# A graph-attention layer with residual and layer norm: the aggregation with the features as the stationary operand, in groups of 1024 rows

## What was changed

- A group is 1024 destination rows instead of 512 (eight groups), and adj rows are laid out so that a partition holds four consecutive rows. A mask activation reads its 128 x 4096 elements in order and writes them in runs of 128 bytes; before, 128 x 2048 elements were read with a stride of 64 elements in the innermost of the loops. There are half as many.
- The numerator instruction covers 128 x 1024, the word transpose 128 x 1024 words.
- `whv` of a source tile is now stationary (128 x 128) and the numerators are streamed, 512 columns a matmul, two matmuls a source tile, into two PSUM banks. The sums so come out with features on the partitions.
- ScalarE copies the sums to SBUF, and TensorE turns them back by a matmul with a constant matrix `turn`. The column of ones takes the place of the 128th feature: the columns of W are stored less their mean (which layer norm takes out again), and `turn` gives the 128th feature as minus the sum of the others.
- The self loop is ORed into the transposed mask words with a constant `eye`, 16 times in all; the load of the diagonal, `self_num` and the multiply-add on the sums are gone from the normal path.
- The ring of numerators has five tiles of 1024 columns. rho of a group is loaded by a ring of two. Stores and rho go through GpSimd's queue.
- Hardware loops are unrolled.

```diff
+    G = H * K
...
-    NG = RT // G
-    H = 2
-    CH = Q * G * H * S
-    CQ = CH // Q
-    CT = CH // P
-    NC = N // CH
-    PAIR = 2 * CT
...
+    MB = 2
     MT = 2
+    PR = 5
     TR = 2
-    PR = 8
     XT = 4
     WB = 2
...
-    adj_rows = adj_dram.rearrange("(n b a h r) j -> r n h (b a) j", **nodes)
...
+    adj_rows = adj_dram.rearrange("(n b h rk) j -> n h rk b j", b=Q, h=H, rk=P)
...
-        acc = [[ctx.enter_context(nc.psum_tensor(f"acc{h}{a}", [P, 512], fp32)) for a in range(G)] for h in range(H)]
...
+        mask_words = mask_sb.rearrange("p m h (i k) -> p m h i k", k=K)
+        mask_bytes = [mask_t[:, k, :].bitcast(u8).rearrange("p (i k) -> p i k", k=K) for k in range(MT)]
+        eye_bytes = eye[:, :, :].bitcast(u8).rearrange("p k (i l) -> p k i l", l=K)
+        acc = [ctx.enter_context(nc.psum_tensor(f"acc{p}", [P, 2, HF], fp32)) for p in range(2)]
+        turned = ctx.enter_context(nc.psum_tensor("turned", [P, 4, HF], fp32))
+        turned_tiles = turned.rearrange("p b (u c) -> p b u c", u=2)
+        tr = [turned[:, k, :] for k in range(TR)]
...
+        def load_adj(queue, s, quadrants):
+            g, c, h = s // (NC * H), s // H % NC, s % H
+            for b in quadrants:
+                queue.dma_start(adj_sb[quadrant(b), s % AR, :, :],
+                                adj_rows[g, h, :, :, c * GR + b * CQ:c * GR + (b + 1) * CQ]
+                                ).then_inc(adj_in[s % AR], 16)
         block = ctx.enter_context(nc.Block())
...
-            def mask(slot, w, rows=slice(0, Q * G)):
-                bits = adj_sb[:, slot, :, :].bitcast(i32).rearrange("p m (a h r) -> p h m r a", a=G, h=H)[:, w]
-                words = mask_sb[:, (slot * H + w) % MR, :].rearrange("p (m r a) -> p m r a", r=S, a=G)
-                return nc.scalar.activation(words[:, rows, :, :], bits[:, rows, :, :], ACT.Relu, scale=MASK_SCALE)
...
+            def mask(s):
+                c, h = s // H, s % H
+                act.wait_ge(adj_in[s % AR], 16 * Q * (s // AR + 1))
+                if c >= MB:
+                    act.wait_ge(mask_t_ready, (c - MB + 1) * H)
+                bits = adj_sb[:, s % AR, :, :].bitcast(i32).rearrange("p m (l w) -> p m l w", l=H)
+                words = mask_sb[:, c % MB, :, h * (HF * K):(h + 1) * (HF * K)].rearrange("p l (m w) -> p m l w", w=P)
+                nc.scalar.activation(words, bits, ACT.Relu, scale=MASK_SCALE).then_inc(mask_ready, 1)
+                load_next(s + AR - 1)
+            for t in range(NX):
+                act.wait_ge(xt_psum, t + 1)
+                if t >= XT:
+                    act.wait_ge(wh_psum, (t - XT + 1) * (K // WB))
+                nc.scalar.copy(xt[:, t % XT, :], tr[t % TR]).then_inc(xt_ready, 1)
+                if t % K == K - 1 and t // K < AR - 1:
+                    load_next(t // K)
...
+            def take_sums(g):
+                act.wait_ge(acc_ready, g + 1)
+                if g > 0:
+                    act.wait_ge(turned_ready, g * (G // 2))
+                nc.scalar.copy(ht[:, 0:HF], acc[g % 2][:, 0, :]).then_inc(ht_ready, 1)
+                act.wait_ge(pt_used, (g + 1) * RT)
+                nc.scalar.copy(ht[:, HF:GR], acc[g % 2][:, 1, :]).then_inc(ht_ready, 1)
...
-            def transpose_mask(g, p, w, first):
-                dve.wait_ge(mask_ready, g * WG + p * (2 * H) + (w + 1))
-                if not (first and w < MT):
-                    dve.wait_ge(pt_ready, g * RT + p * PAIR + (w - MT + 1) * G)
-                nc.vector.transpose(mask_t[:, w % MT, :].rearrange("p (a b i) -> p b a i", a=G, b=Q),
-                                    mask_sb[:, w % MR, :].bitcast(u32).rearrange("p (b a r) -> p b a r", a=G, b=Q)
-                                    ).then_inc(mask_t_ready, 1)
             nc.vector.memset(rho_col[:, RT:P], 0.0)
...
-            def numerators(g, p, k, first, final=False):
-                if k % G == 0:
...
-                from_psum = first and p == 0 and k == 0
-                nc.vector.scalar_tensor_tensor(
-                    out=pt[:, k % PR, :], in0=rho_ps[:, :] if from_psum else rho[:, bass.ds(g * GR, GR)],
-                    scalar=q[:, bass.ds(p * PAIR + k, 1)], in1=mask_bytes[k // G % MT][:, :, k % G],
-                    op0=ALU.max, op1=ALU.min).then_inc(pt_ready, 1)
-                if from_psum:
-                    nc.vector.tensor_copy(rho[:, 0:GR], rho_ps[:, :]).then_inc(rho_ready, 1)
-                    dve.wait_ge(rho_ready, 1)
-            def take_sums(g, h):
-                for a in range(G):
-                    dve.wait_ge(acc_ready, g * G + (a + 1))
-                    nc.vector.scalar_tensor_tensor(
-                        out=num[:, a, :], in0=whv[:, bass.ds(g * G + a, 1), 0:DE].rearrange("p t d -> p (t d)"),
-                        scalar=self_num[:, bass.ds(g * G + a, 1)], in1=acc[h][a][:, 0:DE],
-                        op0=ALU.mult, op1=ALU.add).then_inc(acc_taken, 1)
...
+            def transpose_mask(w):
+                g, c, h = w // (NC * H), w // H % NC, w % H
+                dve.wait_ge(mask_ready, (w // H + 1) * H)
+                if w >= MT:
+                    dve.wait_ge(pt_ready, (w - MT + 1) * K)
+                nc.vector.transpose(mask_t[:, w % MT, :], mask_sb[:, w // H % MB, h, :].bitcast(u32)
+                                    ).then_inc(mask_t_ready, 1)
+                if c == g:
+                    rows = mask_t[:, w % MT, h * HF:(h + 1) * HF]
+                    dve.wait_ge(mask_t_ready, w + 1)
+                    if g == 0 and h == 0:
+                        dve.wait_ge(eye_ready, 1)
+                    nc.vector.tensor_tensor(rows, rows, eye.rearrange("p k i -> p (k i)"),
+                                            ALU.bitwise_or).then_inc(diag_ready, 1)
+            def numerators(n):
+                g, t, w, k = n // RT, n % RT, n // K, n % K
+                if k == 0:
+                    dve.wait_ge(mask_t_ready, w + 1)
+                    if w // H % NC == g:
+                        dve.wait_ge(diag_ready, g * H + w % H + 1)
+                if t == 0:
+                    if g == 0:
+                        dve.wait_ge(rho_first, 1)
+                        dve.wait_ge(q_ready, 1)
+                    else:
+                        dve.wait_ge(rho_in[g % 2], 16 * ((g + 1) // 2 if g % 2 else g // 2))
+                if n >= PR:
+                    dve.wait_ge(pt_used, n - PR + 1)
+                elif n < XT // 2:
+                    dve.wait_ge(wh_psum, FIRST)
+                nc.vector.scalar_tensor_tensor(out=pt[:, n % PR, :], in0=rho[:, g % 2, :], scalar=q[:, t:t + 1],
+                                               in1=mask_bytes[w % MT][:, :, k], op0=ALU.max, op1=ALU.min
+                                               ).then_inc(pt_ready, 1)
+            def clear_denominators(g):
+                dve.wait_ge(turned_ready, (g + 1) * (G // 2))
+                nc.vector.tensor_scalar(den.rearrange("p (b u) -> p b u", u=2), turned_tiles[:, :, :, D], TINY, None,
+                                        ALU.max).then_inc(den_ready, 1)
...
+            def add_residual(g):
+                dve.wait_ge(rden_ready, g + 1)
+                if g > 0:
+                    dve.wait_ge(o_ready, g)
+                for a in range(G):
+                    last = nc.vector.scalar_tensor_tensor(out=y[:, a, :], in0=turned_tiles[:, a // 2, a % 2, 0:D],
+                                                          scalar=rden[:, a:a + 1], in1=x_sb[:, g, a, :],
+                                                          op0=ALU.mult, op1=ALU.add)
+                last.then_inc(y_ready, 1)
...
-            def pair(g, h, p, first, last, scaled=False):
-                for k in range(PAIR):
-                    if scaled and k % VC == 0:
-                        pe.wait_ge(whv_ready, p * (PAIR // VC) + (k // VC + 1))
...
-                            if not isinstance(g, int) or g >= H:
...
-                        if last and k == PAIR - 1:
-                            mm.then_inc(acc_ready, 1)
-                        elif a == G - 1:
-                            mm.then_inc(pt_used, 1)
+            pe.wait_ge(a_in, 32)
+            nc.tensor.matmul(acc[0][:, 1, 0:2], wt[:, :], a_sb[:, :], start=True, stop=True).then_inc(wa_psum, 1)
+            pe.wait_ge(wext_ready, 2)
+            for t in range(NX):
...
+            def aggregate(n):
+                g, t = n // RT, n % RT
+                if g == 0 and t % VC == 0:
+                    pe.wait_ge(whv_ready, t // VC + 1)
+                if t == 0 and g > 1:
+                    pe.wait_ge(ht_ready, (g - 1) * 2)
+                if t == 0 and g == 1:
+                    pe.wait_ge(wh_taken, FIRST)
+                pe.wait_ge(pt_ready, n + 1)
+                first = nc.tensor.matmul(acc[g % 2][:, 0, :], whv[:, t, 0:D], pt[:, n % PR, 0:HF],
+                                         start=t == 0, stop=t == RT - 1)
+                if t == RT - 1:
```

(122 more changed lines are left out.)

492 lines of the change are left out of this document (189 added, 303 removed).

## What the kernel has to compute

```python
def _L0_gnn_ref(x, adj, W, a):
    Wh = x @ W
    e_src = Wh @ a[:d_out]
    e_dst = Wh @ a[d_out:]
    e = jax.nn.leaky_relu(e_src[:, None] + e_dst[None, :], NEG_SLOPE)
    mask = (adj > 0) | jnp.eye(N, dtype=bool)
    e = jnp.where(mask, e, NEG_INF)
    alpha = jax.nn.softmax(e, axis=1)
    return alpha @ Wh

x = _layernorm(x + _L0_gnn_ref(x, adj, L0_gnn_W, L0_gnn_a), axis=-1)
```

## Where the time went without the edit

| what | value |
|---|---|
| time, median of 3 runs | 1067.93 us (1067.46 to 1068.06) |
| span of the profiled execution | 1068.0 us |
| TensorE busy | 982.0 us (92%) |
| ScalarE busy | 999.6 us (94%) |
| VectorE busy | 936.5 us (88%) |
| GpSimd busy | 85.8 us (8%) |
| moved by DMA | 281.32 MB, mean 263 GB/s |
| chain of waits that ended last | PE 50%, ACT 17%, issue 16%, DVE 6%, DMA 4% |

### Its profile

The page is one execution under the profiler, slowest core; times in us unless marked ns, Lnnn a source line. Parts: engine busy times, 40 slices in busy tenths (PEclk is TensorE's granted clock), DMA queues, the critical chain, the costliest instruction groups (busy, mean ns, idle before and its releaser), DMA issues.

```text
span 1068.0 us, 25243 instructions
## 1 busy us (share of the span) xinstructions
PE 982.0 (92%) x8392; PEld 972.8 (91%) x8392; DVE 936.5 (88%) x1591; ACT 999.6 (94%) x357; POOL 85.8 (8%) x94
## 2 busy tenths in 40 slices
PE   7388979899999999999999999999898998999896
PEld 7288969899999989989899999989898998999896
DVE  3398979899898989899898989989898998989795
ACT  3478999999999999999999999999999999999990
POOL 4084000000000000000000000000000000000000
PEclk9789989999999999999999999999999998999998
DMA  9999999999999999999999999999999999999930
GB/s 208 220 209 231 332 260 295 285 256 303 236 323 257 303 285 268 305 239 317 256 300 275 275 306 240 307 255 305 271 279 303 241 310 246 318 260 286 292 68 12
DMA packets 290176, 281.32 MB, mean 263 GB/s; under 512 B 11296, under 2 KB 287968, under 8 KB 290144
## 3 DMA queue, kind: packets, MB, share of 16 engines
q1 hardware_dynamic: 153152, 145.55, 55.9%
q10 hardware_dynamic: 135584, 134.30, 49.7%
q0 software_dynamic: 1408, 1.08, 0.6%
HBM read 276.66 MB, written 4.23 MB: 263 GB/s over the span
## 4 chain that ended last, share of the span: by engine, by line
PE 50%; ACT 17%; issue 16%; DVE 6%; DMA 4%; ACTq 3%; SPq 2%; DVEq 1%; POOL 0%; POOLq 0%
PE acc L782 50%; ACT mask_sb L387 16%; DMA adj_sb<-in_adj_dram 4%; DVE pt L543 4%; ACTq L232 3%; SPq L261 2%; DVE mask_t L486 1%; DVE num L555 0%; ACT std L416 0%; DVE rstd L579 0%; ACT o_sb L423 0%; DVEq L622 0%; DVEq L537 0%; DVE stats L569 0%; ACT pt L373 0%
## 5 line engine op out<-in xcount | busy, mean ns | idle before, releaser
L782 PE MATMUL acc<-whv,pt 128*128 128x129 f32 (+1 forms) x8192 | 953.2, 280 | 54.8 <-DVE pt L543 47.2
L782 PEld LDWEIGHTS acc<-whv,pt 128*128 128x128 f32 x8192 | 946.1, 197 | 62.2 <-issue 50.9
L387 ACT ACTIVATE mask_sb<-adj_sb 128x2048 uint8<-128x2048 int32 (+1 forms) x258 | 967.5, 3993 | 13.3 <-DMA adj_sb<-in_adj_dram 11.8
L543 DVE SCALAR_TENSOR_TENSOR pt<-rho,q,mask_t 128x512 f32<-128x512 uint8 (+1 forms) x1023 | 733.3, 766 | 18.1 <-issue 6.4
L486 DVE STREAM_TRANSPOSE mask_t<-mask_sb 128x512 uint32<-128x512 uint32 x256 | 179.9, 703 | 7.4 <-ACT mask_sb L387 7.2
L348 POOL TENSOR_TENSOR y<-num,rden 128x512 f32<-128x512 f32 x15 | 15.6, 1040 | 862.7 <-DVE rden L564 862.7
L579 DVE RECIPROCAL rstd<-std 128x4 f32<-128x4 f32 x16 | 2.8, 178 | 59.6 <-ACT std L416 59.6
L500 DVE COPY whv<-acc 128x260 f32 x32 | 13.7, 429 | 26.0 <-PE acc L754 25.7
L373 ACT COPY pt<-acc 128x512 f32<-128x512 f32 x16 | 9.4, 586 | 27.4 <-PE acc L743 13.8
L754 PE MATMUL acc<-w_ext,pt 128*128 128x130 f32 x128 | 19.4, 300 | 12.3 <-ACT pt L373 12.3
L754 PEld LDWEIGHTS acc<-w_ext,pt 128*128 128x128 f32 x128 | 17.7, 214 | 12.9 <-ACT pt L373 12.9
(11 more groups left out here) (44 smaller groups left out, 24.0 us busy)
## 6 DMA issues: line engine op xcount, KB each, us to landing
adj_sb<-in_adj_dram ACTq DMA_DIRECT2D x256, 512.0 KB, 10.0
adj_sb<-in_adj_dram SPq DMA_DIRECT2D x256, 512.0 KB, 9.5
out_dram<-o_sb SPq DMA_DIRECT2D x64, 64.0 KB, 7.2
rho<-rho_dram SPq DMA_DIRECT2D x15, 256.0 KB, 8.2
x_sb<-in_x_dram SPq DMA_DIRECT2D x24, 128.0 KB, 9.5
x_sb<-in_x_dram POOLq DMA_DIRECT2D x8, 128.0 KB, 6.3
diag<-in_adj_dram POOLq DMA_DIRECT2D x32, 1.0 KB, 7.2
w_ext<-in_L_gnn_W_dram ACTq DMA_DIRECT2D x1, 64.0 KB, 2.7
```

The lines of the kernel that those rows point to most:

```text
L387: return nc.scalar.activation(words[:, rows, :, :], bits[:, rows, :, :], ACT.Relu, scale=MASK_SCALE)
L543: nc.vector.scalar_tensor_tensor(out=pt[:, k % PR, :], in0=rho_ps[:, :] if from_psum else rho[:, bass.ds(g * GR, GR)], scalar=q[:, bass.ds ...
L782: mm = nc.tensor.matmul(acc[h][a][:, 0:DE], pt[:, k % PR, a * P:(a + 1) * P], whv[:, bass.ds(p * PAIR + k, 1), 0:DE].rearrange("p t d -> p ...
```

## A guess before measuring

ScalarE's masks and TensorE were taken to bound the kernel before, TensorE alone the kernel after. Start 60, stream 880, turning back 14, lower clock and waits 22, tail 16 gave 992, taken as 985 us, range 935 to 1035.

## Timing with the edit

Change in run time: -8.7%.

The kernel after takes 975.07 us (median of 4 runs, 974.28 to 976.06) against 1067.99 us for the kernel before in the same comparison: a ratio of 0.913, with a 95% interval of 0.911 to 0.914. The time falls by 93 us. The forecast was 985 us, in a range of 935 to 1035.

What follows compares the result with a forecast made beforehand.

Steps and rivals of the forecast that it cites:

- ScalarE leaves the path: Masks on ScalarE, read in order: 1.0 to 1.2 ns an element, 525 to 630 us in place of 967.
- The rival: ScalarE's masks: bytes written set 1.95 ns an element; masks stay 1000 us, end near 1085 us; chance of slower 0.09.
- What held the kernel before: Steady part: ScalarE's masks, 967.5 us of 1068, and TensorE's stream, 923 us, its rest waits and lower granted clock.
- The DMA does not bind: Loads of adj: at the 347 GB/s of one stretch they need 775 us, so DMA sets no pace.
- TensorE's stream, 880 us: Aggregation on TensorE: 2048 records of 512 columns, 0.44 us each, about 900 us at most, taken as 880.
- The alternative: TensorE's weight loads: if not hidden, 512-column matmuls gain more and VectorE ends it near 915 us; no separate chance given.
- VectorE's pace: Numerators and transposes on VectorE: 6.1 us a word, 780 us for 128, plus 45 for layer norm: 825 us.
- Lower clock and waits, 22 us: TensorE's steady part: lower granted clock and waits add 22 us to the sum.
- start, 60 us: Before the first aggregating matmul: 60 us, from 56.6 us in the kernel before.
- The tail: After the last matmul: copy, turn, norm and store for eight tiles in place of four, 16 us.
- the early waits: Waits early in the kernel: they may shrink, so the sum of 992 us was taken as 985.

## Afterwards

### Why the prediction was right, and what it did not see

The time, 975 us, lay 10 us under the forecast of 985 and inside its range. The main cause of the gain is that ScalarE's masks, read in order, take 459 us in place of 967 and no longer set the pace: with the strided read put back the kernel after took 1070.4 us, 1.002 of the kernel before, and all 93 us were gone. The masks are necessary and not sufficient; the gain also needs the stores off SyncE's queue, which the prediction did not see. Point by point:

- **ScalarE leaves the path.** Right. An element of a mask costs 0.88 ns in place of 1.95 (estimated: 1.0 to 1.2, an upper bound from a copy of 512 elements). The rival, that the bytes written and not the stride read cost the time, is refuted: in the kernel before, with the read in order and the same bytes written, a mask of 2048 elements took 1.89 us in place of 3.99. The Trainium skill, in "ScalarE: Activation LUTs", step-by-step, gives 0.833 ns an element for every function tried, in fp32 and bf16; the 0.88 here, from int32 to uint8, comes close. In "SBUF — State Buffer", Door 1, the Trainium skill says that SBUF is read in lines of 16 bytes, with a penalty where consecutive accesses go to a new line; a step of 256 bytes does that for every element, and the two durations here agree with it, though no run varied the step.
- **What held the kernel before.** "Waits" and a lower granted clock were named and not explained. The waits were ScalarE's work too: VectorE stood before the reciprocal of the standard deviation (59.6 us in all) until ScalarE, behind by its masks, came to the square root, and TensorE then stood still for 2.4 us in the mean at the turns of 13 groups. With the masks in order and the stores moved, VectorE's wait there fell from 51.3 to 1.2 us (from 100 to 900 us) and TensorE's for VectorE from 38.5 to 2.7. The granted clock was 0.95 to 1.00 in the windows of 100 us before, and 1.00 from 100 to 900 us after, when those gaps were gone.
- **The DMA does not bind.** True for the kernel after, but the step that led there was incomplete, and that it did no harm is luck. It set the bytes of adj against the best rate of a stretch of 13 us (347 GB/s, 775 us in all). A rate says nothing on whether a load is issued in time. The kernel before with its masks in order took 1060 us, not the 985 to 1000 that ScalarE's leaving would give: its SyncE queue carried the stores between the loads of adj, and ScalarE waited 364 us for adj between 100 and 1000 us. With only the stores moved to GpSimd's queue as well, the same kernel took 997.6 us. The change moves them too, and the kernel after with stores and rho put back on SyncE took 1016.8 us in the median. Without this move in the change, the sum would have come out 32 us too low in place of 10 too high.
- **TensorE's stream, 880 us.** Right. From the start of the first to the end of the last aggregating matmul are 898.6 us; 112 of the 128 records that turn the sums lie between them, at 0.11 us each 12 us, which leaves 886, waits included. The 2048 records by themselves are 879. That 2048 long records are cheaper than 8192 short ones by a fixed part in each was right as well: cut into streams of 128 columns the kernel after took 1010.5 us, 35 us more, 5.8 ns a record. The alternative was that weight loads stand in the open in the kernel before, so that long streams gain more and VectorE ends it near 915. This run refutes it: the loads were four times as many, and load and record together came at 5.8 ns.
- **VectorE's pace.** Forecast 6.1 us for four numerator tiles and a transpose; measured 4 x 1.22 + 1.24 = 6.1 us, busy 844.6 us in all (forecast 825). With half of the streamed columns left out the kernel took 904 us, VectorE 92% busy.
- **Lower clock and waits, 22 us, and start, 60 us.** Both too large: the start was 56.6 us as before, and of the 22 about 8 were seen (898.6 less 879 and 12), hardly any by the clock, which stood at 1.00 from 100 to 900 us. The tail was 19.1 us where 16 were said. The terms add up to 992, 18 us over the profiled span of 974.3; 7 of them had been taken off since the early waits might shrink, and that leaves the 10.

The measured 93 us so divide as follows. In-order masks together with the stores' move give 70.4 us (1068 to 997.6), where the masks alone give 8 in the median, with single runs from 20 us better to 12 us worse, and everything but the masks gives nothing. The remaining 22 us lie between that run and the kernel after. There the aggregation goes from 56.3 to 982.9 us, 926.6 us against 898.6, and the tail is 13.6 us against 19.1. The 28 us of the aggregation come from the records, 8192 that start 0.1117 us apart (915 us) against 2048 of 0.429 (879), 36 us less; turning the sums between them puts 12 back, and the waits are 4 us fewer. No remainder is left for the other edits (the self loop and the unrolled loops are among them; they weren't tried alone).

Why a store on SyncE's queue makes adj late is shown in part. Shown is that moving the stores is enough. Two things hold SyncE up around one. It waits in order for ScalarE's output: in the kernel after with stores and rho put back, it issues no adj for about 11 us around one store, and waits 63 us so in all between 100 and 900 us. And issuing itself becomes slow: in the kernel before with in-order masks that wait is only 20.5 us, but an adj load takes 3.07 us to issue (median) where it takes 0.35 with the stores elsewhere, and the four DMAs of a group's output take 5.0 to 7.4 us from 427 us on. The wait alone does no harm: in the kernel before, SyncE waited 107 us for ScalarE's output between 100 and 900 us and adj was in time, since it also waited 520 us for a free slot; with the masks in order those 520 are 13. It is not shown why the issue becomes slow and the lateness grows over the run (in the kernel before with in-order masks TensorE was busy 100 us of 100 between 300 and 400 us, and 87.5 between 900 and 1000), nor why the run times scatter, by 24 to 32 us in four runs and with the change's row order by 110 us in ten. The Trainium skill says in "DMA: Bandwidth & Descriptors", rules for kernel authors, that spreading DMAs over the issuing engines for bandwidth does not help, as all share 16 DMA engines. That is said of bandwidth, and no run here speaks against it; the time still depends on the queue, as one kernel went from 1060 to 997.6 us by another queue for 64 stores of 64 KB.

### What to carry to other kernels

An engine that is busy nearly all the time may hide the next bound right behind it: taking ScalarE's stride out paid 8 us until the queue behind it was cleared, and then 70. Keep stores, which wait for a late result, off a queue that must issue loads in time. Ask how far ahead the issuing engine is, and not only for a rate in GB/s: its waits for a free slot are its slack (520 us before, 13 with the masks in order, 580 with the stores moved as well), and the landing times of sister queues tell when it is gone (14.1 and 11.9 us). Neither gave a warning in the kernel before, where the landing times were 9.5 and 10.0 us, so after such a change look again. Give an activation its elements in order, and a float32 matmul a long stream; the first was worth a factor of 2.2 in the element, the second 5.8 ns a record.

### What the runs showed of the hardware

- ScalarE reads 4-byte elements to bytes at 0.88 ns each in order and at 1.86 to 1.95 ns with a step of 256 bytes (3612 ns for 4096 against 3813 to 3993 ns for 2048; 2048 in order took 1.89 us).
- A float32 matmul of 512 streamed columns takes two records of 0.429 us each, and 8192 records of 128 columns cost 35 us more than 2048 of 512; a 128 x 128 weight load before each is in those 5.8 ns a record.
- Two queues that fetch halves of one slot deliver it at the pace of the later one. With stores on one of them, 512 KB landed in 14.1 us there and 11.9 us on the other; with the stores elsewhere, in 12.2 and 13.0 us.
- SyncE's issue of a 512 KB load took 0.35 us in the median when the queue was ahead and 3.07 us when it was behind.
